# Routed token tiles turned on VectorE in 32-by-32 blocks instead of on TensorE

**Profile.** How to read it: one execution, slowest core, us unless ns; L and a number is a source line. 1 busy time by engine, 2 the same in 40 slices (tenths; PEclk the granted TensorE clock), 3 DMA queues, 4 the chain that set the end, 5 groups by cost and what they waited for, 6 DMA issues and landing times.

```text
span 1075.0 us, 17822 instructions
## 1 busy us (share of the span) xinstructions
PE 1041.2 (97%) x6107; PEld 744.7 (69%) x6108; DVE 624.9 (58%) x1095; ACT 543.7 (51%) x900; POOL 390.5 (36%) x322
## 2 busy tenths in 40 slices
PE   7799999999999999999999999999999999999996
PEld 7554656645666456653377677688999999998785
DVE  5578694896848868487779464322222222223776
ACT  4377776687767877678836521123233223321213
POOL 1232132321324312223343056665364666424421
PEclk9799999999999999999999999999999999999999
DMA  6545424463353623437074016573344543313443
GB/s 197 159 126 139 146 81 117 127 177 97 100 147 95 181 70 98 119 108 225 1 239 134 1 65 256 182 244 109 127 151 157 159 159 107 133 53 116 119 129 118
DMA packets 99473, 141.58 MB, mean 132 GB/s; under 512 B 8464, under 2 KB 52240, under 8 KB 99408
## 3 DMA queue, kind: packets, MB, share of 16 engines
q1 hardware_dynamic: 83040, 103.22, 32.3%
q10 hardware_dynamic: 11088, 20.19, 5.4%
q0 software_dynamic: 5280, 17.31, 4.9%
HBM read 84.59 MB, written 56.10 MB: 131 GB/s over the span
## 4 chain that ended last, share of the span: by engine, by line
PE 85%; ACT 6%; DVE 6%; issue 2%; POOL 1%; DMA 0%; ACTq 0%; SPq 0%; DVEq 0%
PE scores L630 14%; PE scores L1483 13%; PE bank L1447 11%; PE bank L1533 10%; PE scores L704 8%; PE bank L618 8%; PE bank L751 5%; ACT probs L1626 5%; PE scores L529 4%; PE bank L1530 4%; PE scores L1447 2%; PE scores L646 2%; DVE x L1120 1%; PE bank L1461 1%; PE scores L595 1%
## 5 line engine op out<-in xcount | busy, mean ns | idle before, releaser
L1626 ACT ACTIVATE probs<-scores,shift_now 128x1024 f32<-128x1024 f32 (+3 forms) x296 | 273.7, 975 | 86.0 <-PE scores L1483 67.8
L1751 DVE TENSOR_TENSOR key_sum<-key_sum,probs 128x2048 f32<-128x2048 f32 (+1 forms) x96 | 204.5, 2130 | 53.9 <-PE bank L1533 18.8
L1483 PEld LDWEIGHTS scores<-q_stack,k_stack 96*128 96x128 f32 x640 | 105.4, 192 | 141.5 <-ACT probs L1626 71.8
L1483 PE MATMUL scores<-q_stack,k_stack 96*128 96x512 f32 (+3 forms) x640 | 189.9, 407 | 6.1 <-ACT probs L1626 3.3
L1533 PE MATMUL bank<-probs,v_sb 128*32 128x512 f32 (+3 forms) x1184 | 136.7, 534 | 0.0
L630 PE MATMUL scores<-ffn_w,xt_h 128*128 (+1 forms) x608 | 127.5, 331 | 0.2 <-issue 0.2
L1217 POOL TENSOR_TENSOR ffn_w<-raw,ones 128x1408 fp32r<-128x1408 f32 (+4 forms) x36 | 72.1, 2013 | 113.5 <-PE bank L618 98.2
L630 PEld LDWEIGHTS scores<-ffn_w,xt_h 128*128 128x128 f32 x608 | 99.6, 189 | 9.0 <-issue 6.9
L1009 DVE TENSOR_TENSOR ht_l<-scores,ht_h 128x256 fp32r<-128x256 f32 x39 | 16.6, 425 | 147.0 <-ACT ht_h L833 147.0
L1512 POOL TENSOR_SCALAR_AFFINE_SELECT probs<-probs 128x512 f32<-128x512 f32 x40 | 41.6, 1042 | 152.4 <-ACT probs L1626 152.3
L1221 POOL TENSOR_TENSOR ffn_w<-raw,ffn_w 128x1408 fp32r<-128x1408 f32 (+3 forms) x35 | 90.0, 2583 | 2.1
(11 more groups left out here) (250 smaller groups left out, 1813.3 us busy)
## 6 DMA issues: line engine op xcount, KB each, us to landing
q_stack<-turn_scratch SPq DMA_DIRECT2D x48, 256.0 KB, 4.0
k_stack<-turn_scratch SPq DMA_DIRECT2D x48, 256.0 KB, 4.3
x_sorted<-zeros SPq DMA_DIRECT2D x39, 256.0 KB, 4.0
y_sorted<-y_tile ACTq DMA_DIRECT2D x39, 256.0 KB, 2.4
x_tile<-x_sorted ACTq DMA_DIRECT2D x37, 256.0 KB, 2.7
turn_scratch<-turned_h SPq DMA_DIRECT2D x32, 256.0 KB, 2.0
turn_scratch<-turned_l SPq DMA_DIRECT2D x32, 256.0 KB, 2.0
raw<-w_gate SPq DMA_DIRECT2D x8, 704.0 KB, 5.4
```

The costliest lines, as they stand in the source:

```text
L1483: mm = nc.tensor.matmul(scores[:, p, hh, lo:CH], k_stack[0:3 * HD, h, j * P:(j + 1) * P], q_stack[0:3 * HD, i % 2, h, lo:CH], start=True, ...
L1626: nc.scalar.activation(exponents(g, slot)[:, 2 * p:2 * p + 2, lo:CH], scores[:, p, :, lo:CH], ACT.Exp, bias=shift_now[:, p:p + 1]).then_in ...
L1751: nc.vector.tensor_tensor(key_sum[:, :, lo:CH], key_sum[:, :, lo:CH], probs[:, slot % 4, :, lo:CH], ALU.add).then_inc(sum_dve, 1)
```

**Timings so far.**

| | before |
|---|---|
| median of 3 runs | 1075.4 us (1074.27 to 1075.47) |
| the profiled execution | 1076.79 us, its span 1075.0 us |
| PE busy over the span | 1041.2 us (97%) |
| DVE / ACT / POOL busy over the span | 624.9 / 543.7 / 390.5 us |
| PE busy, 760 to 800 us (routed tiles) | 40.00 of 40.00 us, granted clock 1.00 |
| DVE / ACT / POOL busy there | 10.98 / 11.92 / 18.05 us |
| DMA share there | 0.44 |
| routed tiles | from about 698 us to about 961 us |
| tile load `x_tile<-x_sorted` | 256 KB, 37 times from ScalarE's queue, 2.7 us to landing (median) |

**Computes.**

```python
def _moe_forward(x, gate_w, w_gate, w_up, w_down, sw_gate, sw_up, sw_down):   # x: 2048 x 512
    scores = softmax(x @ gate_w)                     # 8 experts
    topk_w, topk_idx = top_k(scores, 2)
    comb = zeros((T, 8)).at[arange(T)[:, None], topk_idx].add(topk_w)
    g = silu(einsum('td,edh->teh', x, w_gate)) * einsum('td,edh->teh', x, w_up)   # h = 352
    routed = einsum('teh,ehd,te->td', g, w_down, comb)
    shared = silu(x @ sw_gate) * (x @ sw_up) @ sw_down
    return routed + shared
x = layernorm(x + attention(x))
x = layernorm(x + moe(x))
```

**Change tried.** A 128-by-512 tile is no longer loaded by one DMA but by four, one for each quarter q of the row. Quarter q of all 128 tokens goes to partitions 32q to 32q+31, where token 32r+b lies in partition 32q+b, columns 128r to 128r+127. VectorE then turns every block of 32 by 32 inside its 32 partitions in one instruction, and writes it to PSUM. After that, partition 32q+i holds features 128q + 32k + i for k = 0 to 3. To match, the host lays out the rows of the routed gate and up weights by quarters, with the same order of features on the partitions. ScalarE's copy and VectorE's subtraction read the blocks and write them in the order of the tokens. The transposes of x on TensorE are gone; those of the hidden values stay. VectorE's turn of tile j+1 stands after its subtraction for the hidden values of tile j-1, and before its product for the hidden values of tile j.

```diff
--- before.py
+++ after.py
@@ -500,7 +500,7 @@
                 load_piece(sp, 2, piece)
             for n in range(2):
                 sp.wait_ge(half_stored[n], 16 * STASHED // 2)
-            sp.wait_ge(xs_first_loaded[1], 16)
+            sp.wait_ge(xs_first_loaded[1], 16 * KC)
             for c in range(STASHED // TPC):
                 wait_scattered(sp, c)
                 for t in range(TPC * c, TPC * (c + 1)):
@@ -572,7 +572,6 @@
                 pe.wait_ge(ffn_low, PIECES)
                 pe.wait_ge(xt_high, 1)
                 pe.wait_ge(xt_low, 1)
-                turn_x_tile(pe, 1, half, 1)
                 tile_product(gate_tile, slot, GATE, j).then_inc(tile_gated, 1)
             elif is_tile(j):
                 if isinstance(j, int) and j == 1:
@@ -594,11 +593,8 @@
                 for k, (k0, kn) in enumerate(HC):
                     mm = nc.tensor.transpose(ht_ps[0:kn, k * P:(k + 1) * P], hidden[:, k0:k0 + kn], ident[:])
                 mm.then_inc(hid_turned, 1)
-            first = isinstance(j, int) and j == 0
             if is_tile(j):
                 tile_product(up_tile, slot, UP, j).then_inc(tile_upped, 1)
-            if has_next(j) and not first:
-                turn_x_tile(pe, j + 1, half, 1 - odd)
             if has_last(j) and is_tile(j):
                 pe_tile_down(pe, j)
 
@@ -630,21 +626,6 @@
                     mm = nc.tensor.matmul(to[:, 0:FH], xs[:, k, :], moving(slot, first + (low * KC + k) * FH, FH),
                                           start=(m == 0 and k == 0), stop=(m == 2 and k == KC - 1))
             return mm
-
-        def turn_x_tile(pe, i, half, odd):
-
-            second = isinstance(i, int) and i == 1
-            if isinstance(i, int) and i < 2:
-                pe.wait_ge(xs_first_loaded[i], 16)
-            else:
-                pe.wait_ge(xs_loaded[odd], 16 * half)
-            if not isinstance(i, int) or i:
-                pe.wait_ge(xt_low, i)
-            else:
-                pe.wait_ge(product_done, 3 * NC)
-            for k in range(KC):
-                mm = nc.tensor.transpose(xt_ps[:, k * P:(k + 1) * P], (x_second if second else x_tile[odd])[:, k * P:(k + 1) * P], ident[:])
-            mm.then_inc(xs_turned, 1)
 
         def pe_turn_x1(pe, s):
             pe.wait_ge(x1_ready, s + 1)
@@ -732,8 +713,6 @@
                             pe_shared_down(pe, half, slot, c - 1, tt, range(2))
                         for tt in range(2):
                             pe_shared_down(pe, half, slot, c - 1, tt, range(2, 3))
-                        if half == 0:
-                            turn_x_tile(pe, 0, 0, 0)
                         for tt in range(2, TPC):
                             pe_shared_down(pe, half, slot, c - 1, tt, range(3))
 
@@ -806,6 +785,12 @@
             act.wait_ge(out_ready, NT - TPC // 2)
             act.dma_start(out_rows[(NT - TPC // 2 - 1) * P:(NT - TPC // 2) * P, :], x1[:, NT - TPC // 2 - 1]).then_inc(out_stored, 16)
 
+        def load_x_tile(engine, to, first_row, landed):
+
+            for q in range(KC):
+                engine.dma_start(to[HD * q:HD * (q + 1)].rearrange("b (r n) -> b r n", r=KC),
+                                 xs_dram[bass.ds(first_row, P), P * q:P * (q + 1)].rearrange("(r b) n -> b r n", b=HD)).then_inc(landed, 16)
+
         def act_split_x(act, i, odd):
 
             act.wait_ge(xs_turned, i + 1)
@@ -815,9 +800,9 @@
                 act.wait_ge(down_done, NT)
             else:
                 act.wait_ge(hid_low, 3 * NC)
-            nc.scalar.copy(xt_of(i)[0][:], xt_ps.rearrange("p (k n) -> p k n", k=KC)).then_inc(xt_high, 1)
+            nc.scalar.copy(by_token(xt_of(i)[0][:]), by_block(xt_ps)).then_inc(xt_high, 1)
             if not isinstance(i, int) or i + 2 < MAX_TILES:
-                act.dma_start(x_tile[odd][:], xs_dram[bass.ds((i + 2) * P, P), :]).then_inc(xs_loaded[odd], 16)
+                load_x_tile(act, x_tile[odd], (i + 2) * P, xs_loaded[odd])
 
         def act_tile(act, j, half, odd):
             if is_tile(j):
@@ -997,10 +982,31 @@
             nc.gpsimd.tensor_tensor(last_rstd[:, part], last_var[:, part], minus_half[:].broadcast_to([P, TPC - 1 if n == 0 else 1]),
                                     ALU.pow).then_inc(last_powered, 1)
 
+        def by_block(tile):
+
+            return tile.rearrange("p (r k b) -> p r k b", r=KC, k=KC)
+
+        def by_token(tile):
+
+            return tile.rearrange("p k (r b) -> p r k b", r=KC)
+
+        def dve_turn_x(dve, i, half, odd):
+
+            second = isinstance(i, int) and i == 1
+            if isinstance(i, int) and i < 2:
+                dve.wait_ge(xs_first_loaded[i], 16 * KC)
+            else:
+                dve.wait_ge(xs_loaded[odd], 16 * KC * half)
+            if not isinstance(i, int) or i:
+                dve.wait_ge(xt_low, i)
+            else:
+                dve.wait_ge(product_done, 3 * NC)
+            nc.vector.transpose(xt_ps, (x_second if second else x_tile[odd])[:]).then_inc(xs_turned, 1)
+
         def dve_split_x(dve, i):
             dve.wait_ge(xt_high, i + 1)
             high, low = xt_of(i)
-            nc.vector.tensor_tensor(low[:], xt_ps.rearrange("p (k n) -> p k n", k=KC), high[:].bitcast(F32),
+            nc.vector.tensor_tensor(by_token(low[:]), by_block(xt_ps), by_token(high[:].bitcast(F32)),
                                     ALU.subtract).then_inc(xt_low, 1)
 
         def dve_tile(dve, j, half, odd):
@@ -1011,6 +1017,8 @@
                 nc.vector.tensor_tensor(ht_l[0:FH - 2 * P, 2], ht_ps[0:FH - 2 * P, 2 * P:3 * P],
                                         ht_h[0:FH - 2 * P, 2].bitcast(F32), ALU.subtract).then_inc(ht_low, 1)
             first = isinstance(j, int) and j == 0
+            if has_next(j):
+                dve_turn_x(dve, j + 1, half, 1 - odd)
             if first:
                 dve_split_x(dve, 1)
             if is_tile(j):
@@ -1074,6 +1082,8 @@
                         done(nc.vector.tensor_copy(totals_b[:], counts_ps[:, TOTALS:TOTALS + P]))
                         assert step[0] == TOTAL_STEPS
                     if half == 0 and c == NC - 1 and tt == 2:
+                        dve_turn_x(dve, 0, 0, 0)
+                    if half == 0 and c == NC - 1 and tt == 3:
                         dve_split_x(dve, 0)
                     dve.wait_ge(down_done, n + 1)
                     if half == 0 and t < STASHED:
@@ -1265,9 +1275,9 @@
                                                      in_=x1[:, t], in_offset=None).then_inc(scattered[(sent - 1) % UNDERWAY], 16)
             wait_scattered(pool, SCATTER_ORDER[-1])
             pool.wait_ge(half_stored[0], 16 * STASHED // 2)
-            pool.dma_start(x_tile[0][:], xs_dram[0:P, :]).then_inc(xs_first_loaded[0], 16)
+            load_x_tile(pool, x_tile[0], 0, xs_first_loaded[0])
             pool.wait_ge(half_stored[1], 16 * STASHED // 2)
-            pool.dma_start(x_second[:], xs_dram[P:2 * P, :]).then_inc(xs_first_loaded[1], 16)
+            load_x_tile(pool, x_second, P, xs_first_loaded[1])
             pool.wait_ge(hid_low, 3 * NC)
             split_piece(pool, 1, 2)
             pool.wait_ge(router_steps, R_STEPS)
@@ -1878,11 +1888,15 @@
     x_across = L0_attn_x.reshape(T, KC, P).transpose(2, 1, 0)
     w_grouped = L0_attn_w_qkv.reshape(KC, P, 3, NG, P).transpose(3, 1, 0, 2, 4).reshape(NG, P, KC, 3 * P)
 
+    def by_quarter(w):
+
+        return w.reshape(E, KC, KC, HD, FH).transpose(0, 2, 1, 3, 4).reshape(E, D, FH)
+
     def by_row(table):
         return table.reshape(NT, P, half).transpose(1, 0, 2).reshape(P, NT * half)
 
     arrays = dict(x=L0_attn_x, x_across=x_across, w_qkv=w_grouped, w_out=L0_attn_w_out, q_gain=L0_attn_q_gain,
-                  gate_w=L0_ffn_gate_w, w_gate=L0_ffn_w_gate, w_up=L0_ffn_w_up, w_down=L0_ffn_w_down,
+                  gate_w=L0_ffn_gate_w, w_gate=by_quarter(L0_ffn_w_gate), w_up=by_quarter(L0_ffn_w_up), w_down=L0_ffn_w_down,
                   sw_gate=L0_ffn_sw_gate, sw_up=L0_ffn_sw_up, sw_down=L0_ffn_sw_down,
                   rope_cos=by_row(np.cos(theta)), rope_sin=by_row(np.sin(theta)), numbers=np.arange(MAX_TILES, dtype=np.float32))
     arrays = {name: np.ascontiguousarray(a) for name, a in arrays.items()}
```

**Outcome.** New time over old: 0.998, so close to no change.

| | before | after |
|---|---|---|
| median of 12 runs | 1075.98 us (1074.2 to 1077.16) | 1073.59 us (1072.61 to 1076.02) |
| span of the profiled execution | 1075.0 us | 1071.4 us |
| PE busy over the span | 1041.2 us | 1027.2 us |
| DVE busy over the span | 624.9 us | 649.5 us |

The ratio is 0.998 (95% interval 0.9973 to 0.9988): 2.4 us faster, where 13 us were forecast. TensorE did lose 14.0 us of busy time, but the kernel did not get shorter by them.

The account below looks back on a forecast made before the run. The prediction took TensorE to bound the routed-tile stage. From 1075.4 us it took off 14 us for the removed transposes and gave back 1 us for the first two tiles: 1062.4 us, range 1058 to 1069.

Parts of the forecast that it names:

- TensorE was taken to bound the stage: Stage of the routed tiles: TensorE busy 40.00 of 40.00 us from 760 to 800 us, so work leaving it saves time.
- The transposes were put at 0.36 us of the round: TensorE's four transposes of x, per routed tile: removing 0.36 us from each of 39 tiles saves 14 us.
- The down product was to end near 806.1 us: Round shown: copy and subtraction of x end near 805.7 us, down product near 806.1 us, so TensorE does not wait.
- VectorE's turn was to take 0.717 us: VectorE, per tile: free at 803.66 us after its hidden-values subtraction, one block turn of 0.717 us ends near 804.38 us.
- Four loads instead of one were to do no harm: ScalarE's issues, 4 x 0.349 = 1.4 us, delay its down-result copy a little; loads land in 2.7 us, wanted after some 13.
- The first two tiles were to give back 1 us: Stage start: GpSimd's eight loads in a row and VectorE's tile 0 turn before awaited evictions cost 1 us.

**Why the prediction was wrong.**

The main cause, outright: in the loop of the routed tiles, TensorE's instruction sequencer (the part that reads its instructions, works on registers and semaphores, and hands matmuls on) and not its array decides when the next gate product starts, and before the change it already did so in every second round and stood level with the array in the others. After the wait for `ht_l` (the low part of the hidden values, the last input of the down product) the sequencer must issue the down product and load two integers from SBUF into registers (0.31 us each by the records, about 0.75 us with the register operations around them), and at the end of each pair of rounds it branches. After the change that takes 2.81 us in one round and 3.33 us in the other, counted from the end of `ht_l`. The array starts the down product about 0.5 us behind `ht_l` and needs about 2.1 us for it. The way from the gate product to the next `ht_l` (3.86 and 3.77 us) has no transpose of x in it.

A pair of rounds took 3.85 + 3.00 + 3.68 + 3.23 = 13.76 us before and 3.86 + 2.81 + 3.77 + 3.33 = 13.77 us after; in each sum the second and fourth terms are the ways from `ht_l` to the gate product. So the removal gave 0.19 us in the round without the branch, where the sequencer then became the limit, and 0.19 us were lost in the round with it. Most of that loss is in the sequencer's records: behind the load of the first integer 0.36 us instead of 0.21 us pass between two of its operations, in all 16 pairs after the change and in none before. Why is open.

The runs bear the cause out. As changed, the kernel took 1073.59 us. With TensorE's loop written out it took 1058.0 us, and most rounds took 6.3 to 6.5 us; with one of the two loads moved ahead of the wait, in every second round, 1066.87 us; with one load more per round, 1095.54 us. The kernel before, with its loop written out, took 1071.07 us, 4.3 us below the 1075.35 us measured beside it, so the sequencer had cost it time as well.

Point by point:

- TensorE was taken to bound the stage because it was busy 40.00 of 40.00 us: this reading led to the error. The ends of matmuls are modelled, 0.3 to 0.4 us for one where they start 0.16 to 0.23 us apart, and so short gaps of the array disappear in its busy time. The Trainium skill, page "Perfetto Trace Analysis", section "Tensor Engine Instruction (MATMUL, LD_WEIGHTS)", says that the profile time of TensorE is a model and not a measurement. The trace agrees: at the end of the loop's body a gap between two groups' starts of 0.85 us instead of 0.70 (812.72 to 813.57 us, before) was shown as busy.
- The transposes were put at 0.36 us of the round, 39 times, 14 us in all. As work of the array the size was nearly right: with the loop written out on both sides, the change was worth 1071.07 - 1058.0 = 13.1 us. With the loop in place it was worth 2.4 us.
- The down product was to end near 806.1 us, with `xt_l` ready at 805.7 us, so that TensorE would not wait: this is the step that failed. It asked only whether data would be there (`xt_l` was, 0.80 us ahead), and not whether the sequencer would. In the trace before, the first weight load of that gate product stands 2.83 us behind `ht_l`, and that distance was there to be read; it stayed at 2.81 us. So the gate product did wait, 0.26 us for the sequencer in one round and 0.70 us in the other.
- VectorE's turn was to take 0.717 us and to fit behind its subtraction for the hidden values: right, it took 0.712 us, and with two turns per tile the kernel took 1074.65 us, 1.1 us more.
- Four loads instead of one were to do no harm: ScalarE's queue issued them in 1.77 us where 1.4 were reckoned, and the gate product waited for none of them. How much four issues cost by themselves was not measured apart.
- The first two tiles were to give back 1 us: they did not. From the first down product of the last chunk to the gate product of tile 0 the traces show 698.40 - 687.93 = 10.47 us before and 696.49 - 686.65 = 9.84 us after, 0.63 us less.
- Where the 2.4 us come from: from the gate product of tile 0 to that of tile 38 the traces show 957.42 - 698.40 = 259.02 us before and 953.54 - 696.49 = 257.05 us after, 1.97 us less. Of these, 0.5 us lie in the 32 rounds of the loop and 1.5 us in the six others. The last rounds are written out, and there a round takes 947.22 - 940.91 = 6.31 us after the change and 6.71 to 6.73 us before. With the 0.63 us at the start this makes 2.6 us, near the 2.4 us of the medians. The two spans differ by 3.6 us, as 1.3 us had already gone ahead of this stage, where the program is the same, and 0.3 us came back behind it; single runs of one kernel lie that far apart.

After the change, the register loads behind the wait and the branch were the price per pair of rounds. Moving both loads ahead of the wait gave nothing back, 1073.24 us, since they need 1.5 us and the sequencer waits only 1.1 us there: the down product then started 0.26 us late. What remains open is how the 15.6 us of the written-out loop divide between the branch and the cheaper register operations with fixed addresses; no run parted the two. An estimate for the branch is 16 x (7.10 - 6.67) = 6.9 us, from the rounds with and without it in the trace after the change; that difference also holds the 0.15 us whose cause is open.

On branches, the Trainium skill, page "Runtime: NRT & Kernel Launch", section "Instruction fetch mechanics", says that runtime control flow is expensive and that kernels prefer full unrolling where possible. The run with the loop written out agrees in its direction: it is 15.6 us below the same kernel with the loop, though the branch is only part of that. No run here shows which mechanism of the branch costs the time.

**What to carry to other kernels.**

Work that leaves a busy engine shortens the kernel only if that engine's array is what the next instruction waits for. Before taking a busy share of 100% on TensorE as its limit, measure the starts: take the distance from the last semaphore that the sequencer waits for to the next product's first weight load, and compare it with the time between starts that the matmuls in between need. Where a loop loads registers behind such a wait, move the loads ahead of it as far as the wait is long, or write the loop out.

**What the runs showed of the hardware.**

- A load of one integer from SBUF into a register of TensorE's sequencer took 0.30 to 0.31 us, and about 0.75 us with the register operations around it. One added load per round, whose address was already worked out, held the sequencer for 0.64 us and cost 22/38 = 0.58 us of kernel time each.
- The compare-and-branch at the end of the loop took 0.208 us on TensorE's sequencer (median; 0.076 to 0.236) and 0.056 us on VectorE's. The Trainium skill, page "Advanced Engine Details and Errata", section "Control Flow Timing", gives about 108 ns for one. The trace has about twice that on TensorE and half of it on VectorE, and here the measurement decides.
- A block turn of 128 by 512 float32 on VectorE took 0.712 us from SBUF to PSUM (median), and 0.717 us from PSUM to SBUF elsewhere in the kernel before.
